# Cross-attention over two contexts: both halves of a unit's transposes in a row, through two PSUM banks

## The diff under test

In steps 1 to 4 of a group (and in step 0 for the unit before) PE now issues both halves of a unit's transposes one behind the other; the first half goes to bank `turned`, the second to bank `y`, which it shares with the transposed sums and the output projection. PE therefore waits, before the second half, for `y` to be free of sums or projections, and before sums and projections for the copies of the halves (`bank_copied`). ACT copies both halves in a row, does the exponential of unit s at the end of step s instead of at the start of the next, keeps the sums behind that exponential (at the end of steps 0 and 1; before, both in step 1), rounds both halves of the context in a row, and spreads x (into `xn`) in step 2 instead of step 0. DVE does `divide` ahead of `maximum` and `shift`. PE's other work is reordered around the pair of transposes. The amount of work is the same.

```diff
--- before.py
+++ after.py
@@ -1181,7 +1181,7 @@
                 act.wait_ge(transposed, 2 * (g * units + u) + a + 1)
                 if real(g - 1):
                     act.wait_ge(valued, 3 * (g - 1) + (1, 1, 2, 2, 3)[u])
-                act.activation(probT[u][:, a, :, :].rearrange("p h i -> p (h i)"), turned[:], ACT.Copy)\
+                act.activation(probT[u][:, a, :, :].rearrange("p h i -> p (h i)"), (turned, y)[a][:], ACT.Copy)\
                     .then_inc(copied, 1)
 
             def keep_sums(g, c):
@@ -1205,34 +1205,30 @@
                     queries_in(0, 0)
                 for s in range(units):
                     one = front if s >= 1 else tail
-                    if one:
-                        exponential(*before(g, s, 1))
                     if s == 0 and front:
                         queries_in(g, 1)
-                    if s == 1 and tail:
-                        keep_sums(g - 1, 0)
+                    if s == 1 and front:
+                        last_keys_in(g)
                     if s == 2 and front:
                         values_in(g, 0)
+                    if s == 2 and ahead:
+                        spread_x(g + 1)
                     if s == 3 and ahead:
                         round_context(g + 1, 0)
+                        round_context(g + 1, 1)
                     if s == 4 and ahead:
                         keys_in(g + 1)
                     if one:
                         copy(*before(g, s, 1), 0)
-                    if s == 0 and ahead:
-                        spread_x(g + 1)
-                    if s == 1 and front:
-                        last_keys_in(g)
-                    if s == 1 and tail:
-                        keep_sums(g - 1, 1)
+                        copy(*before(g, s, 1), 1)
                     if s == 2 and front:
                         values_in(g, 1)
-                    if s == 3 and ahead:
-                        round_context(g + 1, 1)
                     if s == 4 and ahead:
                         queries_in(g + 1, 0)
-                    if one:
-                        copy(*before(g, s, 1), 1)
+                    if front:
+                        exponential(g, s)
+                    if s in (0, 1) and tail:
+                        keep_sums(g - 1, s)
                     if s == 3 and ahead:
                         round_x(g + 1, 0)
                         round_x(g + 1, 1)
@@ -1317,19 +1313,17 @@
                         own.rest_lo(dve, n)
                 for s in range(units):
                     one = front if s >= 1 else tail
+                    if s in (1, 2) and tail:
+                        divide(g - 1, s - 1)
                     if front:
                         maximum(g, s)
                         shift(g, s)
-                    if s == 2 and tail:
-                        divide(g - 1, 1)
                     if one:
                         add_up(*before(g, s, 1))
                     if s == 0 and tail:
                         invert(g - 1, 1)
                     if s == 4 and front:
                         invert(g, 0)
-                    if s == 1 and tail:
-                        divide(g - 1, 0)
                     if s == 3 and ahead:
                         rest_lo(g + 1, 0)
                         rest_lo(g + 1, 1)
@@ -1419,13 +1413,25 @@
                 last.then_inc(scored, 1)
 
             def transpose(g, u, a):
-                n = 2 * (g * units + u) + a
-                pe.wait_ge(exped, g * units + u + 1)
+
+
+                n = g * units + u
+                pe.wait_ge(exped, n + 1)
                 if n > 0:
-                    pe.wait_ge(copied, n)
+                    pe.wait_ge(copied, 2 * n - 1 + a)
+                if a == 1 and g > 0:
+                    if u < 2:
+                        pe.wait_ge(sums_in, 2 * (g - 1) + u + 1)
+                    if u > 2:
+                        pe.wait_ge(ln.added, TILES * (g - 1) + 2 * (u - 2))
                 for h in range(4):
-                    last = pe.transpose(turned[:, h * P:(h + 1) * P], e[u % 3][:, a, h, :], identity[:])
+                    last = pe.transpose((turned, y)[a][:, h * P:(h + 1) * P], e[u % 3][:, a, h, :], identity[:])
                 last.then_inc(transposed, 1)
+
+            def bank_copied(g, s):
+
+                if s == 0 or g < GROUPS:
+                    pe.wait_ge(copied, 2 * (g * units + s))
 
             def times_values(g, tp):
 
@@ -1463,6 +1469,7 @@
             def broadcast_sums(g, c):
 
                 pe.wait_ge(widened, 2 * g + c + 1)
+                bank_copied(g + 1, c)
                 if c == 1:
                     pe.wait_ge(sums_in, 2 * g + 1)
                 elif g > 0:
@@ -1472,6 +1479,7 @@
                 last.then_inc(broad, 1)
 
             def project_out(g, tp):
+                bank_copied(g + 1, 3 + tp)
                 if tp == 0:
                     pe.wait_ge(divided, 2 * g + 2)
                 else:
@@ -1506,30 +1514,28 @@
                         project_keys(g + 1, 0)
                     if one:
                         transpose(*before(g, s, 1), 0)
+                        transpose(*before(g, s, 1), 1)
                     if s == 0 and tail:
                         times_values(g - 1, 1)
+                        broadcast_sums(g - 1, 0)
                     if s == 1 and tail:
                         times_last_values(g - 1)
+                    if s == 1 and front:
+                        project_values(g, 0)
+                    if s == 1 and tail:
                         broadcast_sums(g - 1, 1)
                     if s == 2 and ahead:
-                        turn_context(g + 1, 0)
+                        for c in range(2):
+                            turn_context(g + 1, c)
+                    if s == 3 and front:
+                        times_values(g, 0)
                     if s == 3 and tail:
                         project_out(g - 1, 0)
-                    if s == 4 and ahead:
-                        project_queries(g + 1, 0)
-                    if one:
-                        transpose(*before(g, s, 1), 1)
-                    if s == 0 and tail:
-                        broadcast_sums(g - 1, 0)
-                    if s == 1 and front:
-                        project_values(g, 0)
-                    if s == 2 and ahead:
-                        turn_context(g + 1, 1)
                     if s == 3 and ahead:
                         for part in range(2):
                             turn_x(g + 1, part)
-                    if s == 3 and front:
-                        times_values(g, 0)
+                    if s == 4 and ahead:
+                        project_queries(g + 1, 0)
                     if s == 4 and tail:
                         project_out(g - 1, 1)
```

## The computation

```python
# first layer: 20 heads of 8 channels; the context is both keys and values
q = split_heads(x @ Wq.T, 20)
k = split_heads(ctx @ Wk.T, 20)
v = split_heads(ctx @ Wv.T, 20)
probs = softmax(einsum('bhsd,bhld->bhsl', q, k) / sqrt(8))
out = merge_heads(einsum('bhsl,bhld->bhsd', probs, v))
x = out @ Wo.T + bo + x
# second and third layer (20 heads of 64), then a gated feed-forward layer
x = x + attention(layer_norm(x), layer_norm(x))
x = x + attention(layer_norm(x), ctx)
x = geglu(layer_norm(x)) + x
```

## Baseline

| what | value |
|---|---|
| median of 3 runs | 2943.84 us (2936.42 to 2947.22) |
| the profiled execution's own time | 2939.34 us |
| its span | 2937.5 us |
| PE busy over the span | 2757.3 us (94%) |
| ACT, DVE, POOL busy | 52%, 52%, 29% |
| first stage, 300 to 400 us: PE / DVE / ACT / POOL busy | 89.41 / 70.32 / 58.90 / 37.25 us |
| first stage, 300 to 400 us: granted PE clock | 0.93 |

### Profiler output for the unedited kernel

How to read it: one execution, slowest core, us unless ns; L and a number is a source line. 1 busy time by engine, 2 the same in 40 slices (tenths; PEclk the granted TensorE clock), 3 DMA queues, 4 the chain that set the end, 5 groups by cost and what they waited for, 6 DMA issues and landing times. The chain is left out here.

```text
span 2937.5 us, 93804 instructions
## 1 busy us (share of the span) xinstructions
PE 2757.3 (94%) x39168; PEld 2292.7 (78%) x39168; DVE 1521.5 (52%) x2929; ACT 1533.1 (52%) x2798; POOL 855.2 (29%) x744
## 2 busy tenths in 40 slices
PE   6788988799999999999999999999999999998999
PEld 4566766678888888788877888888888888887888
DVE  4666766755454445444554444444444444444554
ACT  4555555455556556555664555555555555553222
POOL 2333333322232223222331222222222222223343
PEclk7899998889999999999999999999999999999999
DMA  2121121121000000000012000000000100001221
GB/s 75 46 59 43 43 60 46 40 56 31 24 20 15 15 24 20 15 15 24 16 31 70 24 30 22 23 22 22 22 22 22 31 22 22 22 16 47 59 63 50
DMA packets 132912, 97.99 MB, mean 33 GB/s; under 512 B 5088, under 2 KB 132576, under 8 KB 132576
## 3 DMA queue, kind: packets, MB, share of 16 engines
q1 hardware_dynamic: 123936, 82.97, 9.8%
q10 hardware_dynamic: 8640, 9.70, 1.2%
HBM read 71.69 MB, written 20.97 MB: 32 GB/s over the span
## 5 line engine op out<-in xcount | busy, mean ns | idle before, releaser
L269 POOL TENSOR_TENSOR cross_sm_prob<-cross_sm_e,cross_sm_inverse 128x512 f32<-128x512 f32 x160 | 167.2, 1045 | 832.1 <-DVE cross_sm_inverse L249 825.0
L269 POOL TENSOR_TENSOR self_sm_prob<-self_sm_e,self_sm_inverse 128x512 f32<-128x512 f32 x160 | 167.3, 1046 | 671.4 <-DVE self_sm_inverse L249 671.4
L241 DVE TENSOR_REDUCE cross_sm_total<-cross_sm_e 128x8 f32<-128x512 f32 x160 | 109.3, 683 | 193.1 <-ACT cross_sm_e L253 193.1
L747 PEld LDWEIGHTS self_sm_y<-self_wo,self_outs 128*128 128x128 f32 x1280 | 182.3, 192 | 6.7 <-issue 1.4
L747 PE MATMUL self_sm_y<-self_wo,self_outs 128*128 128x160 f32 x1280 | 186.5, 302 | 1.0 <-DVE ln_xo L450 1.0
L227 DVE TENSOR_REDUCE cross_sm_top<-cross_sm_scores 128x8 f32<-128x512 f32 x160 | 110.4, 690 | 147.9 <-PE cross_sm_scores L715 144.3
L747 PEld LDWEIGHTS cross_sm_y<-cross_wo,cross_outs 128*128 128x128 f32 x1280 | 180.3, 190 | 7.0 <-issue 1.4
L747 PE MATMUL cross_sm_y<-cross_wo,cross_outs 128*128 128x160 f32 x1280 | 184.6, 300 | 1.1 <-DVE ln_xo L450 1.0
L583 ACT ACTIVATE cross_outs<-cross_sm_out 128x512 f32<-128x512 f32 x160 | 95.7, 598 | 159.4 <-PE cross_sm_out L735 159.4
L583 ACT ACTIVATE self_outs<-self_sm_out 128x512 f32<-128x512 f32 x160 | 95.6, 598 | 158.1 <-PE self_sm_out L735 158.0
L566 ACT ACTIVATE cross_keys<-cross_sm_proj 128x512 f32<-128x512 f32 x160 | 95.6, 598 | 157.0 <-PE cross_sm_proj L683 156.9
(11 more groups left out here) (202 smaller groups left out, 7640.6 us busy)
## 6 DMA issues: line engine op xcount, KB each, us to landing
x<-ln_xo SPq DMA_DIRECT2D x48, 320.0 KB, 2.5
ln_x<-x SPq DMA_DIRECT2D x48, 320.0 KB, 2.9
ln_xr<-x SPq DMA_DIRECT2D x48, 320.0 KB, 3.1
ip_c_x<-in_ctx SPq DMA_DIRECT2D x16, 512.0 KB, 5.5
cross_c_x<-in_ctx SPq DMA_DIRECT2D x16, 512.0 KB, 4.0
ip_x<-in_x SPq DMA_DIRECT2D x16, 320.0 KB, 4.1
ln_xr<-in_x SPq DMA_DIRECT2D x16, 320.0 KB, 3.7
out<-ln_xo SPq DMA_DIRECT2D x16, 320.0 KB, 2.4
```

Source lines behind the costliest of these rows:

```text
L241: dve.tensor_reduce(self.total[:, u % 2, :, :], self.e[u % 2][:], axis=AX.X, op=ALU.add)\
L269: pool.tensor_tensor(self.prob[r][:], self.e[r][:], self.inverse[:, r, :, :].unsqueeze(3).broadcast_to([P, 2, 4, 64]), ALU.mult).then_inc( ...
L747: last = pe.matmul(sm.y[:, 0:DIM], outs[:, 2 * w + z, block], wo_sb[:, u, :], start=u == 0, stop=u == UNITS - 1)
```

## A guess before measuring

The prediction took PE to set the first stage's pace, 28.6 of 32.0 us per group busy. Gains of 5.2 less 1.6 us per group over some 15 groups gave 54, taken as 50: 2893 us, 8 in 10 between 2864 and 2930.

## Measured

The kernel now needs 2.2% less time.

The changed kernel takes 2879.24 us (median, 2871.87 to 2881.75) against 2943.11 us before: a ratio of 0.9779, 95% interval 0.9759 to 0.9799, so 64 us less. The profiled execution's span is 2879.9 us. All of the gain lies in the first stage: its last store is issued at 530.40 us instead of 590.95 us, 60.6 us earlier, and the spans differ by 57.6 us. (In the kernel before the first stage thus lasts until about 591 us of the span, not 560 us.)

What follows compares the result with a forecast made beforehand.

Steps and rivals of the forecast that it cites:

- The 4.4 us at half clock per group: Step 1, behind PE's wait: granted clock 0.50 for some 4.4 busy us, so about 2.2 us more lost per group.
- all three losses: Step 1, per group: PE's waits for exponential (1.7 us) and division (1.3 us), and half clock (2.2 us), all should go.
- The wait for the division: Step 1, right after the exponential's wait: PE waits 1.3 us per group for a division that the late sums delay.
- The sign of one term: Division ahead of the maximum was claimed to delay the next scores by about 0.4 us, a cost.
- The new waits: Step 3: output projection needs bank y free, 3.6 us of ACT against 2.4 us of PE work, some 1.2 us wait.
- The sum: First stage: net gain 5.2 - 1.6 = 3.6 us per group, over some 15 groups 54 us, taken as 50 us.
- The strongest way to the other side: Step 3: longer bank y wait, clock drops, 2.2 us lost, step 4 scores delayed; about 2960 us; slower by over 0.5%: 0.05.

## Review

### Why the prediction was right, and in which step it was wrong

**The outcome.** Forecast were 2893 us (2864 to 2930) and a faster kernel; measured were 2879.24 us against 2943.11 us. The main cause of the gain is that two delays of step 1, which hid one another, went together: ACT's wait for the load of x, at the spreading of x ahead of the exponential, and the place of DVE's first division behind maximum, shift and sum in its list. PE waited on the later of the two. With only these two edits (the spreading moved from step 0 to step 2, the divisions placed ahead of the maximum), one bank and the old order of PE, the kernel took 2888.68 us, ratio 0.9824 (0.9798 to 0.9850), that is 53 of the 64 us. Each alone gives little: the spreading moved alone 0.9945 (13 us by the medians), the divisions moved alone 0.9960 (11 us). The two add up to 24 us, together they bring 53.

**What bounds the stage.** The prediction said that PE sets the pace and that the time lies in step 1: an idle PE for an exponential behind a late load, then for a division, then work at half clock, 5.2 us per group. That place was right. The 4.4 us at half clock per group were given with a row of only 2 us, but they fit the mean granted clock of 0.93 between 300 and 400 us: 14 us of 100 at 0.50, or 4.5 us per group (an estimate). In the kernel after both waits are gone, the granted clock between 200 and 400 us is 1.00 instead of 0.95 and 0.93, and a group takes 28.5 us instead of 32.5 us.

**The step that failed.** The prediction gave all three losses (the two waits and the half clock) to the spreading: "The change takes the spreading of x to step 2 ..., so all three losses should go". With the spreading moved alone the kernel took 2927.93 us, where 5.2 us less in each of 15 groups would have left about 2863 us. The wait for the division was read as one "that the late sums delay". The trace of the kernel before does not bear that out:

```profile
409.82 0.58 ACT L1191 ACTIVATE ip_sums<-ip_y 128x512 f32<-128x512 f32 x1
410.05 1.22 DVE L1281 TENSOR_REDUCE ip_total<-ip_e 128x16 f32<-128x1024 f32 x1 [1.14 <-ACT ip_e L1178]
411.19 0.68 DVE L1296 TENSOR_TENSOR ip_outs<-ip_out,ip_sums 128x512 f32<-128x512 f32 x1
```

The sums were kept at 410.40 us; the division (L1296) started at 411.19 us, when the sum ahead of it in DVE's list (L1281) was through, and that sum had waited only 1.14 us for the late exponential. So by these lines the division could start about 1.1 us earlier without the load's wait, and no more: maximum, shift and sum fill DVE's list ahead of it with some 1.2 us each. The run with the spreading moved alone shows it: with the sums kept at 406.65 us the division still began only at 409.75 us. PE's wait for it grew from 1.3 to 2.5 us, and the half clock stayed in part of the groups. A wait read from the profile names the condition that came last; here the next one was a microsecond or two behind it and took its place.

**What was luck.** The total came right although the gain was credited to the wrong edits. The change also carries the second edit that the gain needs, and the prediction had booked that one as a cost. Without it the changed kernel takes 2911.93 us, and the spreading alone, which the reasoning rested on, gives 2927.93 us.

**The sign of one term.** The placing of the division ahead of the maximum was booked as a cost of 0.4 us per group. It is the second half of the cause. With the divisions put back in the changed kernel it took 2911.93 us, ratio 0.9898 instead of 0.9779. The cost of 0.4 us shows in no wait of PE in the middle groups; between 300 and 500 us PE waits for scores to be taken over once only, in the last group.

**The new waits.** 1.2 us per group were forecast for the output projection's wait for bank y in step 3. In the middle groups PE does not wait there: the last copy ends at 382.80 us, before the product with the values ends at 383.16 us. A wait of 0.9 us came one step earlier instead, at the second half of the context's transposes. Costs of 1.6 us per group were booked; the waits of PE show 0.9 us.

**The sum.** The forecast was 3.6 us per group over some 15 groups, 54 us, cut to 50 us. By the traces the stage became 60.6 us shorter, which is 4.0 us for each of 15 groups. Of these, 44 us lie in the eleven groups of the middle (4.0 us each), 9.8 us ahead of them and 6.5 us behind them.

**The strongest way to the other side.** The prediction named a longer wait for bank y with the clock falling there. In the middle groups of the change it did not happen. At the two ends of the stage it did: the output projection waits 2.41 us for a copy out of bank y up to 96.60 us and 5.71 us up to 512.39 us, and both times it then takes 2.50 us, at a granted clock of 0.50, instead of 1.35 us. It happens in the middle groups too if the spreading stays in step 0: then PE waits 5.16 us for bank y behind ACT's load wait, the clock falls to 0.50, and the kernel takes 2962.58 us, ratio 1.0068. So the move of the spreading is worth 13 us in the old layout and over 80 us in the new one (2962.58 against 2879.24 us).

**The pair and its bank.** What names the change, both halves of the transposes in a row through two banks, is a small part of the gain. The kernel with only the two edits stands at 0.9824 and the whole change at 0.9779, which is about 13 us, with intervals that just overlap; the profiled spans are 2880.8 and 2879.9 us, where the first comes from the fastest of four executions and the second from the slowest. In its trace the whole change is 7.5 us ahead at the fifth context load (137.41 against 144.88 us) and slower per group after that (28.5 against 27.9 us). How much of the 13 us is real, and which of the remaining edits brings it, stays open. What is shown is that the pair, in this order, needs its second bank: with both halves through one bank the changed kernel took 2984.20 us, PE waiting 0.95 us for each copy. The Trainium skill, "PSUM — Partial Sum Buffer", in its summary of rules for kernel authors, tells authors, where PSUM is read while a matmul runs, to target a different bank, and to guard banks by semaphores. The one-bank kernel keeps to the guard, so what this case adds is the price of taking turns, those 0.95 us. The old order got by with one bank by placing other PE work between the halves: there the wait for a copy was 0.3 us per group.

### What to carry to other kernels

When each engine runs a fixed list, a PE wait can have several conditions, one close behind the other. Before crediting an edit with a wait, write down when each other condition would be met without the one named: here sums at 406.65 us, DVE free for the division at 409.75 us. If two are within a few microseconds, cost them as a pair, and expect either alone to bring little. An instruction that another engine waits for belongs ahead of work with slack in its list, and an instruction that waits for a load belongs behind work that others wait for.

Splitting a hand-over (one engine fills a bank, another empties it) over two banks pays only where the first engine would otherwise wait: 0.95 us per copy with the halves in a row, 0.3 us per group with other work between them. A bank shared with other work also ties that work to every stall of the engine that empties it, as the 5.16 us with the spreading left in step 0 show.

### What the runs showed of the hardware

The fall of the clock is not the same in every group, even behind equal waits. With the spreading moved alone, a wait of PE of 2.49 us ends at 380.98 us and the last unit's product then takes 0.85 us, with the granted clock at 1.00; one group later the wait is 2.51 us and the product takes 1.05 us, with the granted clock at 0.50 (1.2 GHz) from 412 to 414 us. With the divisions put back in the change, a wait of 2.05 us passes at 1.00. In the kernel before, the clock fell after a wait of 2.11 us. From the start of that product to the start of the next scores, over the same work, PE took 2.89 us at full clock, 4.43 us in the later group, and 5.13 us in the kernel before. Thus a wait's price here is its length in some groups, and its length and 1.5 to 2.2 us more in others, and a cost of the clock read from one group carries that error.

The Trainium skill, "TensorE: Matmul & The Clock Gate", section "What's actually happening", says that the gate has two levels, set by how busy PE has recently been. The rows agree in the levels: stretches at rest in one state read 0.50 or 1.00, and values between (0.68, 0.73) stand in stretches in which the clock changed.
